# First pair of weights used whole in float32, and token-tiled projections and experts, in an eight-core attention and mixture-of-experts kernel

## The chip, the cores and the metric

The kernel runs on the 8 cores of one Trainium2 chip, four on each of its two dies. Each core computes one sequence of the batch with the same weights. Nothing is exchanged between cores. The metric is the device time of the slowest core in microseconds.

## The reference

Each sequence is 256 tokens of 256 features. Two blocks follow each other; each ends in a layer norm and a residual sum.

```python
x = x + _layernorm(attn(_layernorm(x)))        # block 0
x = x + _layernorm(ffn(_layernorm(x)))         # block 1
# attn: 16 heads of 128
q, k, v = x @ wq, x @ wk, x @ wv               # 256 -> 16*128 each
scores = rms_norm(q) @ rms_norm(k).T ; out = (softmax(scores) @ v) @ wo
# ffn: layer norm with weights, 16 heads of 128 with biases,
#      rotary embedding, causal mask, softmax, wo; h = x + a
# then 4 experts, the best 2 per token weighted:
raw = softmax(x @ w_gate); top_vals, top_idx = top_k(raw, 2); w = softmax(top_vals)
hmid = gelu(x @ we1 + be1); eout = hmid @ we2 + be2
m = sum over experts of comb * eout ;  return h + m
```

## The kernel before

Everything is written out by hand: each of the five queues (TensorE `pe`, VectorE `dve`, ScalarE `act`, GpSimd `pool`, SyncE `sp`) has its own list of calls, and the order on an engine is the order of that list. Semaphores join them.

The work comes in units V = 0 to 7, four heads each. Units 0 to 3 are block 0, units 4 to 7 block 1. A unit's weights are four pairs of 512 KB (numbered p = 4V + m, m = 0 query, 1 key, 2 value, 3 output), and pairs 32 to 35 are the experts. Pairs of m < 3 are SPLIT: the pair is loaded into one of four `w_stage` buffers, `w_high` gets it rounded to fp32r (ScalarE, or VectorE for a few), and `w_low` gets the rest (`start_w_low` on VectorE for the first five, GpSimd's `split_low` after). A projection is then three passes over fp32r operands, high by high, low by high and high by low. Other pairs are PLAIN: they are loaded into one of five `w_whole` buffers and multiplied in float32. `load_pair(p)` waits until the pair four places back in SPLIT is split; `load_plain` waits until its slot is free.

`project(V, i)` makes one bank of 512 columns. In block 0, and for i = 4 and 5 (values) in block 1, a matmul has 128 tokens as the stationary side and 512 weight columns moving: 6 matmuls. For i < 4 in block 1 it has 128 weight columns stationary and all 256 tokens moving: 12 matmuls (`by_column`). It signals `proj_done`.

At the passage between the blocks, `transpose_x(n, t)` transposes the normalised tile t of 128 tokens, `xT_first` (VectorE) and `xT_second` (ScalarE) copy its two halves to `xT_full`, and `xT_high` and `xT_low` split it. `keep_warm` issues matmuls on zeros. The first projections of unit 4 come in the order of FIRST_ORDER, (4,4), (4,0), (4,1), (4,2), (4,3), (4,5). For each query or key bank `add_bias` (ScalarE) writes `biased`, `swap_halves` (two DMAs on SP) exchanges its partition halves into `swapped`, and VectorE does the rotary embedding: `rotate_a` on `biased`, `rotate_b` on `swapped`, `rotate_sum` adds them. Two rotated banks release the scores of two heads.

At the end, `gate_logits(t)` makes the gate, `expert_in(e)` the first product of an expert over all 256 tokens, `gelu(e)` its activation, `expert_out(e, t)` the second product for one tile, and `bias_terms` adds be2. VectorE adds them up (`add_expert`) and does the last norm.

Of the kernel before, what the change touches and what calls it, by code (L numbers as in the profile page):

```python
# [21 lines left out]
ACT = mybir.ActivationFunctionType  # L22
# [35 lines left out]
def build(nc, x, weights, pack, bo, be2, out):  # L58
# [3 lines left out]
    with ExitStack() as ctx:  # L62
# [84 lines left out]
        ps_in = ps_proj  # L147
# [13 lines left out]
        w_in, whole_in = sems("w_in", STAGES), sems("whole_in", WHOLE)  # L161
# [19 lines left out]
        h0_biased = sem("h0_biased")  # L181
        xn_ready, xT_done, xT_full_done, xT_high_done, xT_ready = (
# [31 lines left out]
        def landed(p):  # L214
            if p in SPLIT:
                return w_in[stage(p)], 16 * (SPLIT.index(p) // STAGES + 1)
            return whole_in[PLAIN.index(p) % WHOLE], 16 * (PLAIN.index(p) // WHOLE + 1)
# [18 lines left out]
        def split_waits(engine, p):  # L236
# [3 lines left out]
            if n >= 0:  # L240
                V, m = n // 3, n % 3
# [4 lines left out]
        def _(sp):  # L246
# [10 lines left out]
            def load_plain(p):  # L257
                n = PLAIN.index(p)
                if n >= WHOLE:
                    wait_out(sp, n - WHOLE)  # L260
# [3 lines left out]
            def load_constants():  # L264
                sp.dma_start(packed[:, P:], pack[:, P:]).then_inc(pack_in, 16)
                sp.dma_start(bo_sb[:], bo.partition_broadcast(P)).then_inc(bo_in, 16)
                sp.dma_start(be2_sb[:], be2).then_inc(be2_in, 16)
# [17 lines left out]
            load_pair(0)  # L285
# [3 lines left out]
            load_constants()  # L289
# [6 lines left out]
            load_plain(15)  # L296
            load_pair(13)
# [133 lines left out]
        def _(act):  # L431
# [17 lines left out]
            def xT_second(n, t):  # L449

                act.wait_ge(xT_done[t], n + 1)
                act.activation(xT_full[:, 1, t * P:(t + 1) * P], ps_proj[t][:, 0:P], ACT.Identity,
                               scale=ln_sb[:, n - 1, 0, 1:2], bias=ln_sb[:, n - 1, 1, 1:2]).then_inc(xT_full_done[t], 1)

# [90 lines left out]
            def gelu(e):  # L545
                act.wait_ge(h1_done, e + 1)
                for ic in range(2):
                    last = act.activation(gelu_all[:, e, ic * T:(ic + 1) * T], ps_in[e % 2][:, ic * T:(ic + 1) * T], ACT.Gelu,
# [9 lines left out]
            start_w_high(0)  # L558
            xT_high(0, 0)
            xT_high(0, 1)  # L560
# [179 lines left out]
        def _(dve):  # L740
# [70 lines left out]
            def xT_first(n, t):  # L811

                dve.wait_ge(xT_done[t], n + 1)
                dve.tensor_scalar(xT_full[:, 0, t * P:(t + 1) * P], ps_s[t][:, 0:P],
# [169 lines left out]
            start_w_low(0)  # L984
# [270 lines left out]
        def _(pe):  # L1255
# [496 lines left out]
```

## Time and profile before

| | before |
|---|---|
| median of 3 runs | 212.74 us |
| lowest and highest run | 211.06 and 227.91 us |
| profiled execution, own time | 211.7 us |
| span of its slowest core (core 2) | 209.9 us |
| spans of the 8 cores | 206.0 to 209.9 us |
| mean granted TensorE clock, by core | 0.988 to 0.998 |
| PE busy | 192.7 us, 92% |
| DVE, ACT, POOL busy | 150.8, 132.3 and 78.2 us |

The span is from the first to the last instruction of the slowest core; 1.8 us of the execution's own time lie outside it. A matmul in float32 shows as two records in the trace (x16 there are 8 matmuls), one in fp32r as one record. Both show as f32 in the rows; the operands tell them apart (`w_high`, `w_low`, `xT_high`, `qkT_*`, `v_high`, `probsT_high` are fp32r).

### The profile page before, as it was taken

The page shows a single profiled execution, that of the slowest core. Times are in us where ns is not written, and L with a number is a line of the kernel's source. Part 1 is how long each engine was busy: PE and PEld are TensorE (multiplying, and loading weights), DVE is VectorE, ACT ScalarE, POOL GpSimd, SP SyncE. Part 2 cuts the span into 40 slices and gives each one's busy share as a digit, 9 for nine tenths or more (in the row PEclk, how much of TensorE's full clock was granted, in tenths as well). Part 3 has the DMA queues.
Part 4 walks back from the last instruction along what each step waited for, and adds up shares of the span by engine and source line. Part 5 has one row for each costly group of instructions (what it writes and reads, how often), then busy time and mean ns, then how long its engine had stood idle before and what let it go on. Part 6 is the DMA issues. An engine that isn't in the chain of part 4 may idle for free.

```text
span 209.9 us, 3865 instructions; the slowest of 8 cores (206.0 to 209.9 us)
## 1 busy us (share of the span) xinstructions
PE 192.7 (92%) x1188; PEld 171.2 (82%) x1188; DVE 150.8 (72%) x421; ACT 132.3 (63%) x434; POOL 78.2 (37%) x72
## 2 busy tenths in 40 slices
PE   1998998899999999999899969999999999989990
PEld 1876786699998899999799858998998878878870
DVE  1477796879788966964847989796998983154374
ACT  2479876788799976771183956959873776343200
POOL 0226395192697480073463270315360020025002
PEclk9999999999999999999999988999999999999999
DMA  4994485445023742004507666565204802300001
GB/s 93 278 216 170 92 215 199 147 156 200 2 101 103 218 181 103 2 0 142 162 19 162 167 154 205 158 189 153 53 8 92 249 0 103 103 2 3 0 0 50
DMA packets 13389, 24.42 MB, mean 116 GB/s; under 512 B 1204, under 2 KB 1976, under 8 KB 13368
## 3 DMA queue, kind: packets, MB, share of 16 engines
q1 hardware_dynamic: 13224, 24.10, 39.6%
q8 instruction: 10, 0.16, 0.3%
q14 instruction: 11, 0.09, 0.1%
q10 hardware_dynamic: 144, 0.07, 0.1%
HBM read 19.70 MB, written 0.26 MB: 95 GB/s over the span
## 4 chain that ended last, share of the span: by engine, by line
PE 65%; DMA 12%; DVE 9%; issue 5%; ACT 4%; SPq 2%; POOL 1%; DVEq 0%; POOLq 0%
PE ps_proj L1306 11%; DMA w_stage<-in_weights 10%; PE ps_proj L1302 7%; PE ps_proj L1396 6%; PE ps_y L1396 6%; PE ps_tr L1360 5%; PE ps_o L1376 5%; PE ps_s L1343 4%; PE ps_s L1339 3%; PE ps_proj L1419 3%; PE ps_tr L1261 3%; PE ps_tr L1325 3%; PE ps_o L1380 2%; DMA swapped<-biased 2%; DVE probs L908 2%
## 5 line engine op out<-in xcount | busy, mean ns | idle before, releaser
L354 POOL TENSOR_TENSOR w_low<-w_stage,w_high 128x1024 fp32r<-128x1024 f32 x19 | 47.8, 2532 | 52.0 <-ACT w_high L441 47.3
L908 DVE TENSOR_SCALAR probs<-probs,inv_sum 128x256 f32<-128x256 f32 (+1 forms) x64 | 20.4, 367 | 0.4
L361 POOL TENSOR_TENSOR rstd<-var_eps,minus_half 128x1 f32<-128x1 f32 (+1 forms) x10 | 6.2, 621 | 35.4 <-DVE var_eps L765 35.4
L1306 PE MATMUL ps_proj<-w_high,xT_high 128*128 128x512 f32 x52 | 18.5, 437 | 0.2 <-DVE qk_rows L858 0.2
L1396 PE MATMUL ps_y<-w_whole,oT 128*128 128x256 f32 x64 | 17.4, 379 | 0.0
L441 ACT ACTIVATE w_high<-w_stage 128x1024 fp32r<-128x1024 f32 x15 | 15.6, 1066 | 2.6 <-DMA w_stage<-in_weights 2.6
L1360 PE MATMUL ps_tr<-packed,probs 128*128 128x128 f32 x112 | 16.2, 274 | 1.1 <-DVE probs L908 1.1
L1261 PE MATMUL ps_tr<-zeros 128*128 128x128 f32 x90 | 12.8, 300 | 4.6 <-DVE zeros L742 4.6
L1306 PE MATMUL ps_proj<-w_low,xT_high 128*128 128x512 f32 x52 | 16.7, 404 | 0.3 <-DVE w_low L825 0.3
L367 POOL TENSOR_TENSOR rstd_qk<-meansq,minus_half_qk 128x4 f32<-128x4 f32 x16 | 16.2, 1013 | 1.3
L872 DVE TENSOR_TENSOR qk_rows<-biased,packed 128x512 f32<-128x512 f32 x16 | 14.3, 904 | 3.2 <-ACT biased L479 2.6
L1306 PE MATMUL ps_proj<-w_high,xT_low 128*128 128x512 f32 x52 | 16.5, 399 | 0.0
L1261 PEld LDWEIGHTS ps_tr<-zeros 128*128 128x128 f32 x90 | 12.3, 215 | 4.7 <-DVE zeros L742 4.6
L502 ACT ACTIVATE probs<-probs,neg_max 128x128 f32<-128x128 f32 (+1 forms) x32 | 14.2, 450 | 2.5 <-DVE neg_max L895 2.5
L1396 PE MATMUL ps_proj<-w_whole,oT 128*128 128x256 f32 x64 | 15.6, 379 | 0.0
L502 ACT ACTIVATE probs<-ps_s,neg_max 128x256 f32<-128x256 f32 x32 | 14.8, 481 | 0.8 <-DVE neg_max L888 0.8
L1360 PEld LDWEIGHTS ps_tr<-packed,probs 128*128 128x128 f32 x112 | 13.0, 141 | 2.5 <-DVE probs L908 1.7
L491 ACT ACTIVATE squares<-ps_proj 128x128 f32<-128x128 f32 x56 | 14.7, 295 | 0.6 <-PE ps_proj L1306 0.2
L841 DVE SCALAR_TENSOR_TENSOR qkT_low<-ps_tr,qk_root_sb,qkT_high 128x512 fp32r<-128x512 f32 x16 | 11.7, 744 | 4.5 <-ACT qkT_high L469 4.4
L883 DVE TENSOR_TENSOR qk_rows<-qk_rows,swapped 128x512 f32<-128x512 f32 x16 | 14.7, 936 | 0.2
L1339 PE MATMUL ps_s<-qk_rows 128*128 128x128 f32 (+1 forms) x64 | 12.7, 338 | 1.9 <-DVE neg_max L895 1.9
L895 DVE CUSTOM_DVE_ANT_0 probs<-ps_s,mask_sb 128x128 f32<-128x128 f32 (+1 forms) x32 | 9.9, 351 | 5.0 <-issue 4.9
(185 smaller groups left out, 524.8 us busy)
## 6 DMA issues: line engine op xcount, KB each, us to landing
w_stage<-in_weights SPq DMA_DIRECT2D x24, 512.0 KB, 6.6
w_whole<-in_weights SPq DMA_DIRECT2D x12, 512.0 KB, 4.9
swapped<-biased SPq DMA_DIRECT2D x32, 128.0 KB, 2.3
packed<-in_pack SPq DMA_DIRECT2D x1, 357.0 KB, 11.2
x<-in_x SPq DMA_DIRECT2D x2, 128.0 KB, 3.4
out<-final SPq DMA_DIRECT2D x2, 128.0 KB, 1.8
bo_sb<-in_bo SPq DMA_DIRECT2D x1, 128.0 KB, 11.7
packed<-in_pack ACTq DMA_DIRECT2D x1, 64.0 KB, 3.4
```

The lines of the kernel that those rows point to most:

```text
L354: pool.tensor_tensor(w_part[1][:, slot(p)], w_stage[:, stage(p)], w_part[0][:, slot(p)].bitcast(F32), ALU.subtract).then_inc(w_split, 1)
L367: pool.tensor_tensor(rstd_qk[:, i], meansq[:, i], minus_half_qk[:], ALU.pow).then_inc(rstd_qk_done, 1)
L441: act.activation(w_part[0][:, slot(p)], w_stage[:, stage(p)], ACT.Copy).then_inc(w_high_done[0], 1)
L491: last = act.activation(squares[:, i % 2, hh * D:(hh + 1) * D], proj_bank(V, i)[:, hh * D:(hh + 1) * D], ACT.Square, accum_out=sumsq[:, i, ...
L502: last = act.activation(probs[:, hd, t, 0:n], src, ACT.Exp, scale=1.0 if layer(U) == 0 else -1.0, bias=neg_max[:, hd, t:t + 1], accum_out= ...
L883: dve.tensor_tensor(qkT_pair(i), qkT_pair(i), swapped[:, i].rearrange("p (h t) -> p h t", h=2), ALU.add).then_inc(rot_done, 1)
L908: last = dve.tensor_scalar(probs[:, hd, t, 0:n], probs[:, hd, t, 0:n], inv_sum[:, hd, t:t + 1], None, ALU.mult)
L1261: pe.matmul(ps_tr[0][:, 0:P], zeros[:], zeros[:], start=True, stop=True)
L1306: last = pe.matmul(proj_bank(V, i)[:], xT_part[a][:, c, (i % 2) * P:(i % 2 + 1) * P], w_cols(4 * V + m, c * GW, GW, w), start=(n == 0), st ...
L1339: last = pe.matmul(ps_s[hd % 2][:, t * T:t * T + n], qkT_full[:, 0, hd, t * P:(t + 1) * P], qkT_full[:, 1, hd, 0:n], start=(t == 0), stop= ...
L1360: last = pe.transpose(ps_tr[hd % 2][:, k * T + q * P:k * T + (q + 1) * P], probs[:, hd, q, k * P:(k + 1) * P], ident_sb)
L1396: last = pe.matmul(dst, oT[:, U % 2, hd, t * P:(t + 1) * P], w_plain(4 * U + 3, hd * E, E), start=first, stop=(U % HALF == HALF - 1 and hd ...
```

## The change

Pair 0 leaves SPLIT and becomes the first PLAIN pair. Its two halves of 256 KB are loaded by separate DMAs (`load_first`), ScalarE copies the transposed input whole to `xT_full` (`xT_whole`), and `project_first` makes the banks (0,0) and (0,1) with two float32 matmuls each in place of six in fp32r. `start_w_high(0)` and `start_w_low(0)` are gone. The constants `bo` and `be2` are loaded later. Pair 5 no longer waits for a buffer. The slots of the later loads move by one, and their waits are for the same work as before.

In the second and third `transpose_x` both halves go to `ps_s[0]` and `ps_s[1]`, so the second tile waits until the first is copied. The banks (4,0) to (4,3) are made by `project_tile`: all four for tile 0, then all four for tile 1, in matmuls of 128 moving columns. `expert_in` is made by tile as well, in four banks, tile 0 of all experts first. `gate_logits` waits for both tiles, and `bias_terms` for all four gelus. No other calls change place on PE; GpSimd's list is the same.

```diff
-SPLIT = [p for p in range(4 * NU) if p % 4 != 3]
+SPLIT = [p for p in range(1, 4 * NU) if p % 4 != 3]
-START = (0, 1, 2, 4, 5)
+START = (1, 2, 4, 5)
-        ps_in = ps_proj
+        ps_in = [*ps_proj, ps_tr[1], ps_o]
+            def load_first(c):
+                sp.dma_start(w_whole[:, 0, c * GW:(c + 1) * GW], weights[c]).then_inc(first_in[c], 16)
...
             load_x(1)
-            load_pair(0)
+            load_first(0)
+            load_first(1)
             load_pair(1)
             load_pair(2)
             load_pair(4)
-            load_constants()
+            load_pack()
             load_pair(5)
...
             load_plain(15)
+            load_bo()
+            load_be2()
...
+            def xT_whole(t):
+                act.wait_ge(xT_done[t], 1)
+                act.activation(xT_full[:, :, t * P:(t + 1) * P], ps_s[t][:, 0:NE * P].rearrange("p (c t) -> p c t", c=NE),
+                               ACT.Copy).then_inc(xT_whole_done[t], 1)
...
                 if n:
                     pe.wait_ge(exp_done, 4 * NG * n)
+                    if t:
+                        pe.wait_ge(xT_full_done[0], 2 * n)
                 for c in range(NE):
-                    dst = ps_proj[t][:, 0:P] if n and c else ps_s[t][:, c * P:(c + 1) * P]
+                    dst = ps_s[c][:, 0:P] if n else ps_s[t][:, c * P:(c + 1) * P]
...
+            def project_first(i):
+
+                for c in range(NE):
+                    if c == 0:
+                        pe.wait_ge(xT_whole_done[i], 1)
+                    pe.wait_ge(first_in[c], 16)
+                    last = pe.matmul(proj_bank(0, i)[:], xT_full[:, c, i * P:(i + 1) * P], w_plain(0, c * GW, GW),
+                                     start=(c == 0), stop=(c == NE - 1))
+                last.then_inc(proj_done, 1)
...
+            def project_tile(V, i, t):
+
+                pe.wait_ge(xT_high_done[t], 2)
+                if i == 1 and t == 0:
+                    pe.wait_ge(y_summed[1], 1)
+                pe.wait_ge(*split_of(4 * V + i % 2))
+                n = 0
+                for a, w in PASSES:
+                    if a == 1 and n == 8:
+                        pe.wait_ge(xT_ready[t], 2)
+                    for hh in range(2):
+                        for c in range(NE):
+                            last = pe.matmul(proj_bank(V, i)[:, hh * T + t * P:hh * T + (t + 1) * P],
+                                             w_cols(4 * V + i % 2, c * GW + (2 * (i // 2) + hh) * D, D, w),
+                                             xT_part[a][:, c, t * P:(t + 1) * P], start=(t == 0 and n == 0),
+                                             stop=(a == 1 and c == NE - 1), skip_group_check=True)
+                            n += 1
+                if t == NT - 1:
+                    last.then_inc(proj_done, 1)
...
             def gate_logits(t):
-                pe.wait_ge(xT_full_done[t], 4)
+                pe.wait_ge(xT_full_done[0], 4)
+                pe.wait_ge(xT_full_done[1], 4)
...
+                if t == NT - 1:
+                    last.then_inc(h1_done, 1)
...
                 pe.wait_ge(be2_in, 16)
+                pe.wait_ge(gelu_done, NX)
```

On ScalarE at the start of the program, the rows from its table load on; `ps_s0` and `ps_s1` hold the transposed input, `w_in0` to `w_in3` are the landings of the weights. Before:

```order
L462 ACTIVATE xT_high<-ps_s0 128x2x128 [waits xT_done0]
L462 ACTIVATE xT_high<-ps_s1 128x2x128 [waits xT_done1]
L437 ACTIVATE w_high<-w_stage 128x1024 [waits w_in1]
L437 ACTIVATE w_high<-w_stage 128x1024 [waits w_in2]
L491 ACTIVATE squares,sumsq<-ps_proj0 128x128 [waits proj_done]
L491 ACTIVATE squares,sumsq<-ps_proj0 128x128 x3
L437 ACTIVATE w_high<-w_stage 128x1024 [waits w_in3]
```

and after, on the same engine:

```order
L471 ACTIVATE xT_full<-ps_s0 128x2x128 [waits xT_done0]
L481 ACTIVATE xT_high<-ps_s0 128x2x128 [waits xT_done0]
L471 ACTIVATE xT_full<-ps_s1 128x2x128 [waits xT_done1]
L481 ACTIVATE xT_high<-ps_s1 128x2x128 [waits xT_done1]
L451 ACTIVATE w_high<-w_stage 128x1024 [waits w_in0]
L451 ACTIVATE w_high<-w_stage 128x1024 [waits w_in1]
L510 ACTIVATE squares,sumsq<-ps_proj0 128x128 [waits proj_done]
L510 ACTIVATE squares,sumsq<-ps_proj0 128x128 x3
L451 ACTIVATE w_high<-w_stage 128x1024 [waits w_in2]
```

The `w_high` of pair 0, which stood ahead of these rows, gives way to two copies to `xT_full`; the `w_high` of pair 4 still stands behind the squares of bank (0,0).

On PE at the passage, the banks (4,0) to (4,3), which are `ps_proj0`, `ps_proj1`, `ps_o` and `ps_tr0`. Before:

```order
L1302 MATMUL ps_proj0<-xT_high,w_high 128x256 x4
L1302 MATMUL ps_proj0<-xT_high,w_low 128x256 x4
L1302 MATMUL ps_proj0<-xT_low,w_high 128x256 x4
L1302 MATMUL ps_proj1<-xT_high,w_high 128x256 x4
L1302 MATMUL ps_proj1<-xT_high,w_low 128x256 x4
L1302 MATMUL ps_proj1<-xT_low,w_high 128x256 x4
```

and after, from the third bank of tile 0 to the first of tile 1:

```order
L1351 MATMUL ps_o<-xT_high,w_high 128x128 x4
L1351 MATMUL ps_o<-xT_high,w_low 128x128 x4
L1351 MATMUL ps_o<-xT_low,w_high 128x128 x4
L1351 MATMUL ps_tr0<-xT_high,w_high 128x128 x4
L1351 MATMUL ps_tr0<-xT_high,w_low 128x128 x4
L1351 MATMUL ps_tr0<-xT_low,w_high 128x128 x4
L1351 MATMUL ps_proj0<-xT_high,w_high 128x128 x4
L1351 MATMUL ps_proj0<-xT_high,w_low 128x128 x4
L1351 MATMUL ps_proj0<-xT_low,w_high 128x128 x4
```

A bank that was finished by 12 matmuls in a row is finished by its second group of 12, with three other banks' groups between.

On PE at the experts, `v_full_49` holds the gelus. Before:

```order
L1407 MATMUL ps_s0<-packed,xT_full 128x4 [waits xT_full_done1]
L1407 MATMUL ps_s0<-packed,xT_full 128x4
L1419 MATMUL ps_proj0<-xT_full,w_whole 128x256 [waits xT_full_done1,xT_full_done0,whole_in3]
L1419 MATMUL ps_proj0<-xT_full,w_whole 128x256 x3
L1419 MATMUL ps_proj1<-xT_full,w_whole 128x256 [waits xT_full_done1,xT_full_done0,whole_in4]
L1419 MATMUL ps_proj1<-xT_full,w_whole 128x256 x3
L1428 MATMUL ps_y<-w_whole,v_full_49 128x256 [waits gelu_done]
```

and after, from the third expert of tile 0 on:

```order
L1467 MATMUL ps_tr1<-xT_full,w_whole 128x128 [waits xT_full_done0,whole_in1]
L1467 MATMUL ps_tr1<-xT_full,w_whole 128x128 x3
L1467 MATMUL ps_o<-xT_full,w_whole 128x128 [waits xT_full_done0,whole_in2]
L1467 MATMUL ps_o<-xT_full,w_whole 128x128 x3
L1467 MATMUL ps_proj0<-xT_full,w_whole 128x128 [waits xT_full_done1,whole_in4]
L1467 MATMUL ps_proj0<-xT_full,w_whole 128x128 x3
L1467 MATMUL ps_proj1<-xT_full,w_whole 128x128 [waits xT_full_done1,whole_in0]
L1467 MATMUL ps_proj1<-xT_full,w_whole 128x128 x3
L1478 MATMUL ps_y<-w_whole,v_full_49 128x256 [waits gelu_done]
```

The first expert's bank is finished, and so its gelu released, after five groups in place of one.

## Rows read from the trace of the kernel before

**Rows 1.** The page: span, and busy time (share of span) of PE.

```profile
span 209.9 us, 3865 instructions; the slowest of 8 cores (206.0 to 209.9 us)
PE 192.7 (92%) x1188; PEld 171.2 (82%) x1188; DVE 150.8 (72%) x421; ACT 132.3 (63%) x434; POOL 78.2 (37%) x72
```

**Rows 2.** Chain of waits, start stage: start us, us, what.

```profile
3.15 10.92 DMA w_stage<-in_weights
14.09 0.98 ACT w_high L437
...
23.57 9.59 DMA w_stage<-in_weights
```

**Rows 3.** Timeline of PE, start: start, us, instruction, [idle before <- releaser].

```profile
9.72 0.73 PE L1306 MATMUL ps_proj<-w_high,xT_high 128*128 128x512 f32 x2
...
20.99 1.06 PE L1325 MATMUL ps_tr<-packed,qk_rows 128*128 128x128 f32 x8 [0.90 <-DVE qk_rows L858]
```

**Rows 4.** Chain of waits at the passage between the blocks.

```profile
104.81 1.41 PE ps_tr L1306 x6
106.22 2.90 PE ps_proj L1302 x24
...
109.14 0.85 ACT biased L479 x2
...
110.51 3.82 DMA swapped<-biased
```

**Rows 5.** Timeline of PE, passage: the two stretches in which it idles.

```profile
116.63 0.74 PE L1302 MATMUL ps_proj<-xT_high,w_high 128*128 128x256 f32 x4 [0.40 <-ACT biased L479]
...
122.96 2.05 PE L1339 MATMUL ps_s<-qk_rows 128*128 128x128 f32 x8 [1.88 <-DVE neg_max L895]
```

**Rows 6.** Timeline of DVE, passage, two rotate_sum.

```profile
118.16 0.69 DVE L883 TENSOR_TENSOR qk_rows<-qk_rows,swapped 128x512 f32<-128x512 f32 x1
...
119.56 2.69 DVE L883 TENSOR_TENSOR qk_rows<-qk_rows,swapped 128x512 f32<-128x512 f32 x1
```

**Rows 7.** Timeline of POOL, same place.

```profile
119.31 5.16 POOL L354 TENSOR_TENSOR w_low<-w_stage,w_high 128x1024 fp32r<-128x1024 f32 x2 [7.31 <-ACT w_high L441]
```

**Rows 8.** Timeline of PE, gate_logits(1): two windows, ending after its first and third record.

```profile
188.60 0.27 PE L1407 MATMUL ps_s<-packed,xT_full 128*128 128x4 f32 x1 [0.75 <-ACT xT_full L452]
188.60 0.50 PE L1407 MATMUL ps_s<-packed,xT_full 128*128 128x4 f32 x3 [0.75 <-ACT xT_full L452]
```

**Rows 9.** Chain of waits: float32 matmuls of 128 and of 256 columns.

```profile
98.77 3.57 PE ps_tr L1261 x32
...
180.57 3.46 PE ps_proj L1396 x16
```

**Rows 10.** Core 2 by stretches: us, busy of PE, PEld, DVE, ACT, POOL, granted clock, DMA.

```profile
125.00:126.00 1.00, 1.00 (x4) 0.80 (x3) 0.94 (x8) 0.00 (x0) 0.00 (x0) 0.50 0.76 174
```

**Rows 11.** Timeline of PE, core 2: project(6,0), the next column projection.

```profile
128.72 0.64 PE L1302 MATMUL ps_proj<-xT_high,w_high 128*128 128x256 f32 x4
```

**Rows 12.** Timeline of PE, core 4: the same stretch from scores(4,2) to project(6,0).

```profile
123.93 1.55 PE L1339 MATMUL ps_s<-qk_rows 128*128 128x128 f32 x8 [1.89 <-DVE neg_max L895]
...
128.08 0.64 PE L1302 MATMUL ps_proj<-xT_high,w_high 128*128 128x256 f32 x4
```

**Rows 13.** Chain of waits, experts and tail.

```profile
186.71 1.28 ACT L543
...
188.60 0.61 PE ps_s L1407 x4
189.21 3.56 PE ps_proj L1419 x16
...
203.78 0.48 DVE h L964
```

**Rows 14.** Timeline of ACT, gelu(0).

```profile
191.08 0.84 ACT L548 ACTIVATE v_full<-ps_proj,packed 128x256 f32<-128x256 f32 x2 [2.53 <-PE ps_proj L1419]
```

More of the change, by code:

```diff
@@ L1277, in project @@
                 m = i % 2 if by_column else i // 2
-                tiles = range(NT) if by_column else (i % 2,)
                 if V % NG == 0:
-                    for t in tiles:
-                        pe.wait_ge(xT_high_done[t], layer(V) + 1)
+                    pe.wait_ge(xT_high_done[i % 2], layer(V) + 1)
                 else:
@@ L1296, in project @@
                     if V % NG == 0 and a == 1:
-                        for t in tiles:
-                            pe.wait_ge(xT_ready[t], layer(V) + 1)
+                        pe.wait_ge(xT_ready[i % 2], layer(V) + 1)
                     for hh in range(2 if by_column else 1):
@@ L1409, in gate_logits, with expert_in @@
                 last.then_inc(logits_done, 1)
-            def expert_in(e):
+            def expert_in(e, t):
                 pe.wait_ge(*landed(4 * NU + e))
-                for t in range(NT):
-                    pe.wait_ge(xT_full_done[t], 4)
-                if e >= 2:
-                    pe.wait_ge(gelu_done, e - 1)
+                pe.wait_ge(xT_full_done[t], 4)
+                if e == 1 and t == 0:
+                    pe.wait_ge(y_summed[1], 2)
                 for ic in range(2):
                     for c in range(NE):
-                        last = pe.matmul(ps_in[e % 2][:, ic * T:(ic + 1) * T], w_plain(4 * NU + e, c * IM + ic * P, P), xT_full[:, c],
-                                         start=(ic == 0 and c == 0), stop=(c == NE - 1), skip_group_check=True)
-                last.then_inc(h1_done, 1)
+                        last = pe.matmul(ps_in[e][:, ic * T + t * P:ic * T + (t + 1) * P], w_plain(4 * NU + e, c * IM + ic * P, P),
+                                         xT_full[:, c, t * P:(t + 1) * P], start=(t == 0 and ic == 0 and c == 0),
+                                         stop=(c == NE - 1), skip_group_check=True)
+                if t == NT - 1:
+                    last.then_inc(h1_done, 1)
             def expert_out(e, t):
@@ L1453, in _ @@
             keep_warm(1)
-            project(0, 0)
-            project(0, 1)
+            project_first(0)
+            project_first(1)
             project(0, 2)
@@ L1578, in _ @@
             project(4, 4)
-            project(4, 0)
-            project(4, 1)
-            project(4, 2)
-            project(4, 3)
+            project_tile(4, 0, 0)
+            project_tile(4, 1, 0)
+            project_tile(4, 2, 0)
+            project_tile(4, 3, 0)
+            project_tile(4, 0, 1)
+            project_tile(4, 1, 1)
+            project_tile(4, 2, 1)
+            project_tile(4, 3, 1)
             project(4, 5)
@@ L1688, in _ @@
             gate_logits(1)
-            expert_in(0)
-            expert_in(1)
+            expert_in(0, 0)
+            expert_in(1, 0)
+            expert_in(2, 0)
+            expert_in(3, 0)
+            expert_in(0, 1)
+            expert_in(1, 1)
             expert_out(0, 1)
```

34 lines of the change are left out of this document (20 added, 14 removed).

## The prediction

> **What bounds the kernel now.** I read the page first, then the chain of waits from front to back, then the timeline of each engine where the chain leaves PE. PE is busy 92% of a span of 209.9 us [rows 1], so nearly everything that adds PE time adds to the end, and a change can gain only where PE waits. The change touches three places.
>
> At the start the chain is not PE's. It is the fourth pair of weights: issued at 3.15 us, it lands 10.92 us later, and ScalarE's `w_high` of pair 4 starts on it at 14.09 [rows 2]. Behind that on ScalarE stand the squares of banks (0,1) to (0,3), from which the norms and the first `transpose_qk` follow; PE reaches that transpose early and idles 0.90 us [rows 3].
>
> At the passage PE runs without a gap from project(4,4) (104.81 + 1.41 = 106.22) into the column projections [rows 4]: the second tile's input is there before PE asks for it. A bank takes 12 matmuls, and 24 take 2.90 us [rows 4], 0.121 us each, 1.45 us a bank. The end of bank (4,1) at 106.22 + 2.90 = 109.12 then sets the chain: bias 0.85 us, a swap DMA of 3.82 us [rows 4], then the rotary embedding on VectorE. PE waits twice for what comes of it, 0.40 us before project(5,2) and 1.88 us before scores(4,2) [rows 5]. After that the chain is mostly PE's.
>
> At the experts the chain is PE without a gap. It starts at 188.60, where gate_logits(1) has waited for `xT_second` behind a table load of 1.28 us on ScalarE, and leaves PE for the tail at 203.78 [rows 13].
>
> **The start: about 0.** Removed are a `w_high` on ScalarE and a `w_low` on VectorE; ScalarE gains two copies. PE may start somewhat before its 9.72 [rows 3]. But what stands last is the landing of pair 4. The same 2 MB of weights go ahead of it in the queue, in one more DMA, and the constants and pair 5 stand behind it. So `w_high` of pair 4 starts at about 14.1 as before, with all that follows. On PE the two banks cost 4 float32 matmuls of 512 columns. Eight of 256 take 3.46 us [rows 9], 0.43 each, so 0.865 each here and 3.46 in all, for 12 in fp32r at 1.41/6 = 0.235 [rows 4], 2.82: 0.64 us more on PE. The earlier start and the 0.90 us of idle at 20.99 [rows 3] cover it; uncovered it would show as up to 0.7. The next chain link, the load that is issued at 23.57 and takes 9.59 us [rows 2], waits for the split of pair 5, whose place is unchanged. If pair 4 is a little earlier, up to 0.5 us is gained. I take 0, between -0.5 and +0.7.
>
> **The passage: 5.4 us.** No wait is taken away, as PE had none there. The column work becomes 96 matmuls of 128 columns in place of 48 of 256. The trace has no fp32r matmul of 128 columns. If only columns counted, each would cost half of 0.121, 0.060. If the loading of the stationary side sets a floor, it is more, and the trace shows such a floor in float32: after the first of gate_logits' records (4 columns wide) ends at 0.27 us, the third ends at 0.50 [rows 8], 0.115 us for each, while 32 records of 128 columns take 3.57 us [rows 9], 0.112 each. A record of 4 columns is no shorter than one of 128, and both carry a 128x128 load. A load as large stands before every fp32r matmul. The upper end for one pass is the 0.121 of the 256-column matmul itself, which carries the same load. I take 0.115, nearest to the row with the fewest columns: 12 x 0.115 = 1.38 us a group of 12.
>
> The Trainium skill's page "TensorE: Matmul & The Clock Gate", section "LDWEIGHTS (loading the stationary operand)", puts a load at its column count over 1.2 GHz, 107 ns for 128, whatever moves afterwards; the 0.115 of rows 8 agrees. The same page's section "Back-to-back issue gap" gives an isolated matmul N/2.4 + 2.5 ns, 56 ns for 128 columns; by that the work would cost no more than before, which is the second rival below.
>
> Now the order. Before, bank (4,1) was done two banks after 106.22. Now it is done after six groups: four of tile 0, then (4,0) and (4,1) of tile 1. That is 6 x 1.38 = 8.28 us against 2.90, 5.4 us later. ScalarE's bias, SP's swaps and VectorE's whole list (its `rotate_a` of (4,0) stands first and waits) move by this. So do ScalarE's bias of (5,0), which waits for the first `rotate_sum`, and `w_high` of pair 24 behind it, on which GpSimd waits. PE itself is at project(5,2) 8 x 1.38 - 4 x 1.45 = 5.2 us later than before, so it still finds its bias 0.4 + 0.2 us late. Both waits of rows 5 stay, and PE resumes at scores(4,2) 5.4 us late. Behind it PE is full and makes nothing good. By 0.110 or 0.121 it would be 5.0 or 5.8.
>
> **The experts: 1.1 us.** Their waits start where they did, since both gate_logits now wait for both tiles. The second `transpose_x` waits for `xT_first`, but `xT_second` still stands behind the table load, 186.71 + 1.28 [rows 13], which covers that. gate_logits(0), which ran in PE's idle time, now stands on the path: 4 records of 0.11, 0.44 us. `expert_in` is the same columns in twice the records: 32 matmuls, 64 records x 0.112 = 7.17 us for 32 records x 0.216 (3.46/16 [rows 9]) = 6.92, or 0.25 more. gelu(0) comes after five groups of 0.89 instead of one expert. The gates end at about 189.65 and five groups at 194.1; gelu takes 0.84 [rows 14] until about 195.1, when PE, one group further, has just ended: 0.1 us of wait. `bias_terms` waits for gelu(3), behind the copy of the combination weights and gelu(2) on ScalarE: about 200.95 against 200.65 at which PE comes to it, 0.3 us. Queued behind are the last four expert_out, and for them VectorE's sums. Sum 0.44 + 0.25 + 0.1 + 0.3 = 1.1, between 0.6 (both waits hidden) and 1.5. The tail behind is unchanged. The later `bo` and `be2` cost nothing: SP issues them before a wait of some 10 us, and they are used at the end.
>
> **Sum.** 0 + 5.4 + 1.1 = 6.5 us on the profiled execution's own 211.7 (209.9 of span, 1.8 outside): **218.2 us**. The median of 212.74 is 1.0 above that execution, with one run far off among three, so I stay with 211.7 as base. The case's own bounds are 211.7 + 5.0 + 0.6 - 0.5 = 216.8 and 211.7 + 5.8 + 1.5 + 0.7 = 219.7.
>
> **Rivals.**
>
> *The clock falls in the thinner stretch.* After the 1.88 us wait core 2 runs some 3.4 us at a granted 0.50, the 1.2 GHz level [rows 10]; core 4, with the same wait, doesn't. From scores(4,2) to project(6,0) core 2 needs 128.72 - 122.96 = 5.76 us [rows 5, 11], core 4 4.15 [rows 12]: the fall costs 1.6 us. The new stretch is 11 us of a kind of matmul that this trace doesn't have, followed by both waits. If the slowest core falls once more or for longer, 1.6 to 3.3 us are added: **220.6**, at 2.4. Against it: most cores keep the full clock through the waits, as core 4 does.
>
> *Columns set the price.* At 0.060 us a matmul a group is 0.72 us, PE's work is as before, but bank (4,1) is still done six groups after 106.22: 4.35 against 2.90, 1.45 us late. With the experts 211.7 + 1.5 + 1.1 = **214.3**. For it: in fp32r 256 columns take 0.121 and 512 take 0.235, so columns do count there. Against it: rows 8.
>
> *Not slower: the port collision dissolves.* A `rotate_sum` takes 0.69 us, but the one of (4,3) 2.69 [rows 6]; it starts within GpSimd's `w_low` of two pairs [rows 7] and gets through only between them. That is 2.0 us ahead of PE's wait of 1.88. If the shifted order separates the two, 2.0 us are gained and, with a shorter wait, the 1.6 of the clock too. It outweighs the rest if 6 groups cost less than 2.9 + 3.6 - 1.1 = 5.4 us, that is under 0.075 us a matmul; at 0.060 the time is 211.7 + 1.5 + 1.1 - 3.6 = **210.7**. Against it: GpSimd's work is released through the same `rotate_sum`, so both shift alike.
>
> *Narrow fp32r loses its single pass.* A float32 matmul of 128 columns costs two records, 0.223 us [rows 9]. At that price a group is 2.68, eight are 21.4 against 5.8, PE comes 15.6 us late to project(5,2) and the waits of rows 5 are mostly eaten: 211.7 + 13.3 + 1.1 = **226.1**. Nothing in the trace speaks for it.
>
> **How the numbers follow.** Chances: forecast 0.61, clock 0.11, columns 0.14, collision 0.07, lost pass 0.07. The range leaves out the last two and little besides: 213.3 (columns, with the start's 0.5 and half of the experts' slack off) to 221.8. Two per cent, about what a measurement of this kernel can tell from no change, is 4.2 us, so slower by more begins at about 216. That holds nearly all of the forecast, the clock and the lost pass: 0.75. Within 2% are the columns, the collision and the low end of the forecast: 0.23. Faster by over 2% needs several of the gains at once: 0.02.
>
> **What the profile will show.** `project_tile`'s 96 matmuls in about 11.0 us, 0.115 each; 5.8 would be the columns rival, 21 the lost pass. The first bias of block 1 starts 6 us after project(4,4) ends or later, and the swap of bank (4,1) 9 us after it. `w_high` of pair 4 starts at 14.1, within 0.5. The 2.69 us `rotate_sum` and both PE waits stay. gelu(0) starts near 194 if the passage is subtracted, 3 us later than the 191.08 of rows 14. I am wrong if PE waits at the passage for something that this trace doesn't show, or if pair 4 lands early because `bo` no longer follows it in the queue.

## The result

The changed kernel took **234.53 us** (median of four runs, 231.85 to 235.03), the kernel before beside it 218.49 (211.06 to 227.91, four runs): a ratio of 1.108, interval 1.096 to 1.119, slower. (Ratios here leave out runs in which part of the chip alone was slowed.) I had said 218.2, 213.3 to 221.8. The direction was right, the size was not.

The profiled execution took 234.31 us. Its page, where rows 1 stood before: span, busy time of PE, and the granted clock in 40 slices.

```profile
span 231.8 us, 4023 instructions; the slowest of 8 cores (228.9 to 231.8 us)
PE 219.7 (95%) x1264; PEld 197.8 (85%) x1264; DVE 146.2 (63%) x420; ACT 133.8 (58%) x435; POOL 76.5 (33%) x72
...
PEclk9988888888888888888888888888889999997998
```

PE is busy for 27 us more, while the edits add 76 records. The row of the clock says why. The slowest core, 5, by stretches (us, busy of PE, PEld, DVE, ACT, POOL, granted clock, DMA share, GB/s):

```profile
10.00:15.00 5.00, 5.00 (x16) 3.04 (x15) 2.87 (x3) 4.00 (x12) 0.69 (x2) 0.93 0.95 311
15.00:50.00 35.00, 34.19 (x182) 29.65 (x181) 26.94 (x51) 28.16 (x116) 19.60 (x21) 0.81 0.54 148
...
170.00:175.00 5.00, 5.00 (x34) 4.79 (x34) 4.97 (x8) 4.12 (x11) 3.23 (x1) 0.85 0.00 0
175.00:205.00 30.00, 29.55 (x177) 26.05 (x176) 18.56 (x77) 14.93 (x54) 2.47 (x3) 1.00 0.34 98
205.00:210.00 5.00, 3.79 (x29) 3.47 (x28) 1.64 (x6) 2.30 (x4) 0.69 (x2) 0.91 0.02 3
210.00:215.00 5.00, 5.00 (x36) 5.00 (x35) 2.47 (x18) 0.12 (x1) 2.62 (x2) 0.75 0.00 0
```

All eight cores fall to 0.81 at 13 to 15 us and return at 173 to 174; in the profile of before none does. Core 5 also falls to 0.50 at 209, after the wait ahead of the gates. The chain of waits at the start, answering to [rows 2]:

```profile
3.06 8.98 DMA w_stage<-in_weights
...
13.12 1.03 ACT squares L510 x8
14.15 0.55 ACT w_high L451
...
23.53 9.94 DMA w_stage<-in_weights
```

`w_high` of pair 4 starts at 14.15, the predicted time by another path: what stands last ahead of it is no longer the landing of pair 4 but ScalarE's squares of bank (0,0). The passage, answering to [rows 4], and then the gates and the first experts, answering to [rows 13], in the chain:

```profile
114.68 1.58 PE ps_tr L1334 x6
116.26 3.14 PE ps_proj L1351 x24
119.40 1.60 PE ps_o L1351 x12
121.00 1.60 PE ps_tr L1351 x12
122.60 3.20 PE ps_proj L1351 x24
```

```profile
205.63 1.28 ACT L562
...
207.62 1.03 PE ps_s L1456 x8
208.65 3.12 PE ps_proj L1467 x16
...
225.65 0.48 DVE h L984
```

A narrow matmul takes 0.133 us (3.20/24); times 0.81 that is 0.108. The waits of [rows 5] are gone: PE has no gap from 114 us to past 165.

### The profile page after: what moved, and what is told of

Read it like the earlier page. It is cut to its first block, busy times and chain, and to the rows that moved or that the text cites. A ratio compares the mean times of both kernels' runs of the same rounds, so it can differ in the third digit from the quotient of the medians.

```text
span 231.8 us, 4023 instructions; the slowest of 8 cores (228.9 to 231.8 us)
## 1 busy us (share of the span) xinstructions
PE 219.7 (95%) x1264; PEld 197.8 (85%) x1264; DVE 146.2 (63%) x420; ACT 133.8 (58%) x435; POOL 76.5 (33%) x72
## 4 chain that ended last, share of the span: by engine, by line
PE 73%; DMA 8%; DVE 6%; ACT 5%; issue 3%; SPq 1%; POOL 1%; DVEq 0%; POOLq 0%; ACTq 0%
PE ps_proj L1334 11%; PE ps_proj L1330 8%; DMA w_stage<-in_weights 8%; PE ps_proj L1444 6%; PE ps_y L1444 6%; PE ps_tr L1408 5%; PE ps_o L1424 5%; PE ps_s L1391 4%; PE ps_s L1387 4%; PE ps_tr L1280 3%; PE ps_proj L1351 3%; PE ps_tr L1373 3%; PE ps_o L1428 2%; PE ps_proj L1467 2%; DVE probs L928 2%
## 5 line engine op out<-in xcount | busy, mean ns | idle before, releaser
L368 POOL TENSOR_TENSOR w_low<-w_stage,w_high 128x1024 fp32r<-128x1024 f32 x19 | 46.2, 2444 | 62.8 <-ACT w_high L455 58.1
L892 DVE TENSOR_TENSOR qk_rows<-biased,packed 128x512 f32<-128x512 f32 x16 | 12.6, 796 | 12.1 <-ACT biased L498 9.9
L1444 PE MATMUL ps_y<-w_whole,oT 128*128 128x256 f32 x64 | 19.7, 420 | 0.0
L1408 PE MATMUL ps_tr<-packed,probs 128*128 128x128 f32 x112 | 18.2, 299 | 0.9 <-DVE probs L928 0.9
L1280 PE MATMUL ps_tr<-zeros 128*128 128x128 f32 x90 | 13.9, 317 | 4.1 <-DVE zeros L762 4.1
L1444 PE MATMUL ps_proj<-w_whole,oT 128*128 128x256 f32 x64 | 17.2, 408 | 0.0
L1280 PEld LDWEIGHTS ps_tr<-zeros 128*128 128x128 f32 x90 | 13.4, 232 | 4.2 <-DVE zeros L762 4.1
L1408 PEld LDWEIGHTS ps_tr<-packed,probs 128*128 128x128 f32 x112 | 14.5, 152 | 2.4 <-DVE probs L928 1.5
L1444 PEld LDWEIGHTS ps_proj<-w_whole,oT 128*128 128x128 f32 x64 | 12.5, 207 | 1.7
L867 DVE TENSOR_TENSOR probsT_low<-ps_tr,probsT_high 128x512 fp32r<-128x512 f32 x16 | 10.5, 684 | 5.4 <-ACT probsT_high L531 5.2
## 6 DMA issues: line engine op xcount, KB each, us to landing
packed<-in_pack SPq DMA_DIRECT2D x1, 357.0 KB, 10.4
```

The source lines that it names most:

```text
L368: pool.tensor_tensor(w_part[1][:, slot(p)], w_stage[:, stage(p)], w_part[0][:, slot(p)].bitcast(F32), ALU.subtract).then_inc(w_split, 1)
L892: dve.tensor_tensor(qkT_pair(i), biased[:, i].rearrange("p (h t) -> p h t", h=2), rope(0), ALU.mult).then_inc(rot_a_done, 1)
L1280: pe.matmul(ps_tr[0][:, 0:P], zeros[:], zeros[:], start=True, stop=True)
L1408: last = pe.transpose(ps_tr[hd % 2][:, k * T + q * P:k * T + (q + 1) * P], probs[:, hd, q, k * P:(k + 1) * P], ident_sb)
L1444: last = pe.matmul(dst, oT[:, U % 2, hd, t * P:(t + 1) * P], w_plain(4 * U + 3, hd * E, E), start=first, stop=(U % HALF == HALF - 1 and hd ...
```

## The experiments

Where an edit is a part of the change or its reversal, the part's diff stands above; the diffs here are shortened to the calls that change. "Full" is a core whose mean granted clock over its span is 0.95 or more. A core that falls at the start ends near 0.86, and costs its run some 15 us, as the slowest core is the time.

**First chip: one part at a time.** e1 has the start alone, e3 the passage alone, e4 the experts alone, e2 all but the start.

> The kernel before with the start alone changed: pair 0 whole, loaded in halves, two float32 matmuls of 512 columns per bank, later bo and be2. The changed kernel ran its cores at a granted 0.81 from about 14 us to about 174 us, in four of four executions on nearly all cores. Theory A (the float32 banks at the start bring the clock down): mean clocks of 0.86 on most cores in nearly every execution, 224 us or more, the fall at 13 to 15 us. Theory B (the fall comes from the passage or the experts, or from the chip on the day and not from the change): clocks of 0.98 and above as often as in the kernel before, and 211 to 213 us where the clock holds.

> The changed kernel with its start put back: pair 0 split in high and low as before, the old loads. Passage and experts by token tile stay. Theory A: the clock holds at 0.98 and above as often as in the kernel before, and the time is the kernel before plus 5.4 for the passage and 1.1 for the experts, 218 us. Theory B: 0.86 on most cores as in the changed kernel, 232 us or more.

> The kernel before with the passage alone changed: transposes into two banks with the second tile behind the copies of the first, banks (4,0) to (4,3) by token tile in matmuls of 128 columns, both gate_logits behind both tiles. Where the clock holds: 96 matmuls of about 0.115 us, 5.4 us for the passage and 0.4 for the gates, 217.5 us. Theory A: clock as in the kernel before. If the thinner matmuls bring the clock down: 0.81 or 0.50 from the passage on, in more executions than before.

> The kernel before with expert_in alone by token tile in four banks, bias_terms behind the last gelu, gate_logits as before. The first estimate was 0.25 for the records and 0.4 for the two waits, 0.7 us in all: 212.4 us where the clock holds. Theory A: clock as in the kernel before.

Before: 227.16 us (226.05 to 227.87, 17 runs), with a fallen core in every run. e1: 227.68, ratio 1.002 [0.999, 1.005]. e2: 235.60, 1.039 [1.031, 1.047]. e3: 234.10, 1.029 [1.023, 1.035]. e4: 229.91, 1.011 [1.006, 1.015]. At a lowered clock the passage and the experts add up, 2.9 + 1.1 = 4.0% against the 3.9% of e2, and the start adds 0.2. e1 gave theory A's clocks and times and e2 theory B's, but as the kernel before falls here too, neither decides anything, and I took the fall for the chip's. That was half the truth: 20 of its 136 core spans were full, and none of e1's 96.

**Second chip: the changed kernel again, and three rivals.**

> The changed kernel itself, beside the kernel before in the same chip's rounds. Theory A (the 234.5 against 218.5 of the first comparison is mostly the clock: the granted clock is 0.81 over the first 170 us in every core of one kernel's runs and only in some of the other's; at one clock the edits add up to what the single ones gave, start 0.2%, passage 2.9%, experts 1.1%): a ratio of 1.035 to 1.047 where both have the lowered clock. Theory B (the three edits together cost more than their sum): a ratio above 1.06 here too.

> The kernel before with one thing changed: each of the 48 fp32r matmuls of 256 columns of the by-column projections of project(4,0) to (4,3) is issued as two of 128 columns, tile 0 and tile 1 one behind the other; banks are finished in the order of before, and start and experts are as before. Theory A (the price of the passage is that of 48 more matmuls, each no cheaper than one of 256 columns; the order of the groups adds nothing where PE has no wait left): 48 x 0.133 = 6.4 us at a granted 0.81, less up to 0.9 us of the wait ahead of scores(4,2), so 5.5 to 6.4 us and a ratio of 1.024 to 1.028, as far as the passage alone (1.029). Theory B (what counts is that bank (4,1) is closed after six groups in place of two, and all that follows the bias and the swap comes late): this kernel closes it after two groups of twice the length, 3.2 us later, and a ratio of 1.010 to 1.015.

```diff
-matmul(bank[:, hh * T:(hh + 1) * T], w_cols(...), xT_part[a][:, c])
+for t in range(NT):
+    matmul(bank[:, hh * T + t * P:hh * T + (t + 1) * P], w_cols(...),
+           xT_part[a][:, c, t * P:(t + 1) * P])
```

> The kernel before with the same instructions, but the transposed input of the first block is multiplied by zero as it is copied (its low part is the difference of the copy with itself), so that queries, keys, values and scores of the first block are zeros; the second block works on ordinary numbers. The output is therefore not the reference's. Theory A (the fall of the granted clock to 0.81 at 13 to 14 us goes with what the matmuls move, the numbers themselves): the clock stays at 1.00 through the first block, until about 100 us, and may fall to 0.81 in the second; the time is 6 to 8 us below the kernel before. Theory B (the fall goes with the density of PE's work alone): 0.81 from 14 us on as before, and the same time within 1%.

```diff
-activation(xT_part[0][..], src, Copy)
+activation(xT_part[0][..], src, Copy, scale=1.0 if n else 0.0)
```

> The changed kernel with more of the idle matmuls on zeros ahead of the gates, 3 in place of 2 ahead of the last transpose and 5 in place of 2 behind it, into a bank that nothing reads; they fill the 0.37 and 0.83 us in which PE waits there. Theory A (the clock rival of the prediction is at work at the experts: one core or two of a run fall to the half level behind this wait, and the slowest core is one of them): no core falls to 0.50 there, no core's mean clock is below 0.855, and the time is 1.3 to 2.5 us below that of the changed kernel in this job. Theory B (the half level has another cause, or costs nothing that the tail does not cover): the same time as the changed kernel within 0.5 us, with falls to 0.50 as before.

```diff
-keep_warm(2); transpose_x(2, 1); keep_warm(2); gate_logits(0)
+keep_warm(3); transpose_x(2, 1); keep_warm(5); gate_logits(0)
```

Before: 226.57 us (210.88 to 236.29, 17 runs), 98 of 136 core spans full, all eight in 3 runs. e5: 234.93 (6 runs), none of 48 full; ratio 1.102 [1.095, 1.110]. My theory A had a clause, "where both have the lowered clock", and the chip did not grant it: the ratio is above theory B's 1.06, but the changed kernel falls where the kernel before mostly does not. As nothing but the start part differs before 13 us, the start became the suspect. e7: 211.62 us, all eight full in 9 of 10 runs (the tenth took 234.97, with four fallen cores): with zeros in the first block the fall nearly goes away, even though the second block has ordinary numbers. Theory A of e7 holds in the clock. Its "may fall in the second" did not happen in the nine, so they gain 15.0 us on the median of the kernel before and not 6 to 8.

e6: 247.18 us (226.53 to 248.18, 8 runs), 48 of 64 core spans full, all eight in 2 runs; ratio 1.069 [1.049, 1.090], unclear. It was my error: the edit caught the by-column projections of all four groups of block 1, 192 more matmuls where I had costed 48. Its full cores took 224.4 us against 207.6, 16.8 us for 192, or 0.088 each after the waits that they eat; its chain shows 5.31 us for 48 of them, 0.111 each. It gives the price and leaves the order of the groups open.

e8: 232.67 us (6 runs) against 234.42 for five of e5's runs, 1.8 us less, within theory A's 1.3 to 2.5. (e5's sixth run, 241.92, had four cores near 0.817, a much longer fall, and would make it 2.3.) No core's mean clock in e8 is below 0.855, where 9 of the 40 core spans of those five are. The falls behind this wait are of two kinds, though: to 0.50 at 209 us on core 5 of the changed kernel's profile, to 0.81 once more at 215 us on cores 6 and 7 of e5's. e8's profile has neither, and how the 1.8 us divide between them stays open. It is the prediction's clock rival, in another place and wider than I had drawn it.

**Third chip: what in the start does it.**

> The kernel with the start part alone, once more, because in the second comparison all 48 core spans of the changed kernel had the lowered clock, while 98 of 136 of the kernel before did not, on one chip, and because the fall comes at 13 to 14 us, before anything but the start differs. Theory A (the start part makes the fall to 0.81 certain: two banks of float32 matmuls of 512 columns without a gap from 9.2 us on): all cores of all runs at a mean clock of about 0.86, spans 223 to 227 us, whatever the kernel before does; where the runs of before keep the full clock in most cores its cores are 16 us shorter. Theory B (the fall belongs to the chip and the moment): the share of cores at full clock is as in the kernel before, within a third.

> The changed kernel without its start part (passage and experts as changed, start as before). Theory A (only the start part brings the early fall): the share of cores at full clock is as in the kernel before in this job, and such cores take 207.7 + 3.2 + 1.5 = 212.4 us; the cores at 0.81 take 230.4. Theory B (the passage or the experts have a part in it): clearly fewer cores at full clock than in the kernel before, though the fall is at 14 to 17 us in every core that has it.

> The start part alone, with the copy that feeds its eight float32 records multiplied by zero (so banks (0,0) and (0,1) come out as zeros and the output is not the reference's); every instruction and wait is as in the start part. Theory A (it is the numbers that these float32 matmuls move that bring the fall): the share of cores at full clock is that of the kernel before or above it. Theory B (it is the gapless issue, or the earlier start of PE): all cores at 0.86, as with the start part.

```diff
-activation(xT_full[..], ps_s[t][..], Copy)
+activation(xT_full[..], ps_s[t][..], Copy, scale=0.0)
```

> The kernel before with three idle calls on zeros (6 records, about 0.66 us) between its first four banks, 2 us in all, against the 0.9 us in which PE waits at 21 us. Theory A (the fall goes with how thickly matmuls on real numbers stand in the first 5 to 7 us): more cores at full clock than in the kernel before, such cores at 207.7 + 1.1 = 208.8 us, and a lower median if all eight keep it. Theory B (it does not matter at that grain): the same share of cores, and 1.1 us more in each.

```diff
-project(0, 0); project(0, 1); project(0, 2); project(0, 3)
+project(0, 0); keep_warm(3); project(0, 1); keep_warm(3); project(0, 2); keep_warm(3); project(0, 3)
```

Before: 212.68 us (211.07 to 234.64, 23 runs), all eight full in 16 runs. e9: 227.20 us, 2 of 48 core spans full, ratio 1.070 [1.064, 1.075]. e11: 211.20 us, all eight full in 11 of 12 runs, ratio 0.997 [0.994, 1.001]. Both issue the same instructions; core 5 of e9 and then of e11 by stretches:

```profile
10.00:15.00 5.00, 5.00 (x17) 2.96 (x16) 3.09 (x4) 4.35 (x15) 1.23 (x2) 0.97 0.99 297
15.00:100.00 85.00, 84.95 (x476) 76.72 (x475) 62.27 (x128) 66.19 (x240) 42.67 (x41) 0.81 0.37 112
```

```profile
5.00:15.00 10.00, 10.00 (x44) 7.88 (x43) 4.43 (x10) 5.15 (x16) 2.04 (x4) 1.00 0.90 269
15.00:100.00 85.00, 83.07 (x527) 73.49 (x526) 66.09 (x142) 65.61 (x243) 45.66 (x43) 1.00 0.40 126
```

The zeros are the stationary side; the 512 weight columns that move are the same. No matmul reads the two banks before the transpose at 20.60 us, and the fall has come by then. So what brings the fall is the numbers that the eight float32 records multiply, on top of what follows them. e12 kept all eight cores full in 12 of 12 runs: 212.45 us, 210.91 to 214.29, ratio 0.998 [0.995, 1.001]. The timeline of PE on its core 2 shows what was put in:

```profile
10.91 0.62 PE L1306 MATMUL ps_proj<-w_high,xT_low 128*128 128x512 f32 x2
11.38 0.83 PE L1261 MATMUL ps_tr<-zeros 128*128 128x128 f32 x6
11.96 0.71 PE L1306 MATMUL ps_proj<-w_high,xT_high 128*128 128x512 f32 x2
```

e10: 233.62 us (216.74 to 240.52), all eight full in 2 of 8 runs; its full cores took 211.8, the others 231.0, near theory A's 212.4 and 230.4. But 2 of 8 is fewer than 16 of 23, and so are 48 of 64 full core spans than 164 of 184, as theory B said, though its first 100 us are those of before; in its profile the fall comes at 16 to 17 us. Whether that is chance stays open.

**The parts at full clock, on the spread start.**

> The kernel before with its first four banks spread by idle calls on zeros, as before. Theory A (spreading takes the early fall away on other chips too): all or nearly all core spans at full clock, 208.5 us each, 211 to 213 us in all, in this job also; where the kernel before has a fallen pair of cores in many runs (226 to 228 us) the median is 6% below it. Theory B (the twelve runs were one chip's luck): falls in some cores of most runs as in the kernel before.

> The changed kernel, with idle calls on zeros between its first matmuls: two calls (4 records) between the two of each float32 bank, three calls behind each of the first three banks, 2.9 us in all with a PE that starts 0.4 us earlier. Theory A (spreading takes the fall away here too): most cores at full clock, 212.4 us each + 1 to 2 for the idle calls, and a time of 217 to 219 us in runs where all keep it, in place of 234.9. Theory B (float32 matmuls of 512 columns bring the fall however they are spread at this grain): all cores at 0.86, 235 to 237 us.

```diff
 project_first: matmul(c == 0)
+keep_warm(2)
 project_first: matmul(c == 1)
...
-project_first(0); project_first(1); project(0, 2)
+project_first(0); keep_warm(3); project_first(1); keep_warm(3); project(0, 2); keep_warm(3)
```

> The spread start with the passage part of the change, the experts as before, against the spread start alone in the same job, at full clock in both. Theory A (the prediction's: both PE waits stay): 5.0 to 5.8 us more. Theory B (the waits of rows 5 are eaten by the later PE): 96 matmuls of 0.1115 against 48 of 0.121 are 4.9 us more PE work, less 0.4 and up to 1.88 of waits, so 2.6 to 3.5 us more, with no wait ahead of project(5,2) and scores(4,2) in the trace.

> The spread start with project(4,0) to (4,3) alone issued as twice the matmuls of 128 columns, tile by tile within each pair, banks finished in the order of before. Theory A (the price of the narrow matmuls is all there is): as the spread passage within 0.5 us. Theory B (the order of the groups costs or gains by itself, since bank (4,1) is closed two groups earlier here, after 4 x 1.34 us in place of six): 1 to 2.7 us apart from the spread passage.

These ran on the third chip again, so e13 repeats e12 and does not try another chip. e16's edit is e6's, for group 4 alone. Before: 213.06 us, all eight full in 11 of 17 runs. e13: 212.56, in 12 of 12. e14: **219.52** (218.66 to 223.07), in 6 of 6, ratio 1.033 [1.028, 1.037]. e15: 217.92, in 6 of 6, ratio 1.028 [1.023, 1.032]. e16: 216.35, in 5 of 6, ratio 1.020 [1.014, 1.026]. Theory A of e14 holds in the clock, 0.5 us above its range in time, and the changed kernel costs 7.0 us more than e13.

e15 costs 5.4 us more than e13, the number of its theory A and by neither theory's mechanism. First the timelines of PE, DVE and POOL on core 2 of e13: both waits and the long `rotate_sum` of [rows 5 to 7].

```profile
115.24 0.74 PE L1302 MATMUL ps_proj<-xT_high,w_high 128*128 128x256 f32 x4 [0.61 <-ACT biased L479]
121.56 1.55 PE L1339 MATMUL ps_s<-qk_rows 128*128 128x128 f32 x8 [1.88 <-DVE neg_max L895]
...
118.16 2.69 DVE L883 TENSOR_TENSOR qk_rows<-qk_rows,swapped 128x512 f32<-128x512 f32 x1
...
117.91 5.15 POOL L354 TENSOR_TENSOR w_low<-w_stage,w_high 128x1024 fp32r<-128x1024 f32 x2 [7.48 <-ACT w_high L441]
```

The same on core 1 of e15, which stands equally at the passage (104.61 against 104.62 us):

```profile
107.24 1.34 PE ps_o L1348 x12
...
121.56 0.69 DVE L899 TENSOR_TENSOR qk_rows<-qk_rows,swapped 128x512 f32<-128x512 f32 x1
...
121.74 5.12 POOL L365 TENSOR_TENSOR w_low<-w_stage,w_high 128x1024 fp32r<-128x1024 f32 x2 [11.86 <-ACT w_high L452]
```

GpSimd's `w_low` now starts 0.18 us behind the `rotate_sum`, not 0.25 ahead of it, and the `rotate_sum` takes 0.69 us. The long `rotate_sum` is gone in all eight cores of e15, and so are both waits, and when the scores end that the two waits had held up (123.11 and 125.08) this core has lost 2.0 us. Then other cores lose more. The chain of waits on core 7 of e15:

```profile
127.27 2.06 SPq L282
...
129.38 0.58 SPq L282
...
130.00 0.57 SPq L256
...
130.62 7.34 DMA w_stage<-in_weights
...
137.99 1.06 ACT w_high L452
...
139.12 2.35 POOL w_low L365
...
141.61 1.62 PE ps_proj L1331 x6
```

On the timelines of core 7 of e13 (first line) and of e15:

```profile
125.34 1.62 SPq L254 DMA_DIRECT2D w_stage<-in_weights  x3
...
130.00 1.63 SPq L256 DMA_DIRECT2D w_stage<-in_weights  x3
```

A weight load (L256) stands in SP's queue behind the swaps of the biased banks (L282), which are now late: it comes 4.7 us later than in e13. It is issued at 130.0, lands at 138.0, and PE waits 2.60 us for its `w_low`. Four cores of e15 wait there, 0.94 to 2.60 us, and none of e13.

Over the eight cores the stretch from the first column projection to the second gate is 3.8 us longer in e15 than in e13 (84.9 against 81.1, means). By rows that is 96 x 0.1115 - 48 x 0.121 = 4.9, less 2.0 of old waits and plus 0.9 of the new one (means). Behind the gates come another 0.9: gate_logits(0), which stands behind the wait in e15, and two cores that fall to 0.50. That makes 4.7 us in the mean core; that the slowest core collects the worst of each, and so 5.4, is argued and not shown.

e16 waits for the same `w_low` in five cores, 0.71 to 1.38 us (mean 0.6), and its stretch is 84.5 us: 4.9 - 2.0 + 0.6 = 3.5 longer than e13's, 0.4 short of e15's. In time e16 is 1.6 us below e15, which is theory B's 1 to 2.7 and not theory A's 0.5. But only 0.4 of it lies in the passage, where width is all but everything, and B's reason, the order of the groups, does not carry it. The rest lies mostly behind the gates (1.0 in the mean core), whose old order e16 keeps.

The experts in the chain of core 2 of e13, then of core 1 of e14:

```profile
185.59 0.61 PE ps_s L1407 x4
...
200.77 0.48 DVE h L964
```

```profile
190.04 1.03 PE ps_s L1458 x8
191.07 1.89 PE ps_proj L1469 x16
...
206.44 0.48 DVE h L984
```

15.18 us and 16.40: the experts cost 1.2 at full clock.

e14's 7.0 us have a third part. Its cores reach the first column projection at 107.0 us in the mean, those of e13 at 105.6. e14 has four more idle calls than e13, 0.9 us, so up to 0.9 of the 1.4 belong to the spreading and not to the change; its float32 banks also take more of PE. Its stretch up to the gates is 3.8 us longer, as in e15. From the gates on it is 1.6 longer in the mean: the experts' 1.2, and on two cores a fall to 0.50.

**A fourth chip.**

> The kernel before with its first four banks spread, a third time. Theory A (the spread start takes the fall away whatever the chip): all eight cores at full clock in at least 9 of 10 runs, 211 to 213 us, however often the kernel before falls in this job; where that is in most runs, the median is 6% below it. Theory B (it only lowers the chance): fewer runs with a fallen core than in the kernel before, but some, and on a chip that falls readily most.

> The changed kernel with the spread start, again. Theory A: all cores at full clock in nearly all runs, 218.5 to 220.5 us. Theory B: its float32 matmuls of 512 columns are the heavier load, so on a chip on which the kernel before falls often this one still falls, 235 to 237 us in those runs.

Before: 212.48 us (210.93 to 233.70), all eight full in 13 of 17 runs. e17: 212.44, in 11 of 12, ratio 1.000 [0.997, 1.004]; the twelfth run took 224.51. e18: 220.41, in 6 of 6, ratio 1.040 [1.034, 1.047], within its theory A. e17 meets theory A's 9 of 10, but one fall is also what theory B allows, and the chip is not one that falls readily. The spread start is no lower in its median where the kernel before keeps its clock, but means over all runs are 212.4 against 217.2 (e12), 212.7 against 217.7 (e13) and 213.6 against 215.5 (e17). Neither spread kernel met a chip like the first, where the kernel before falls in every run; that it helps there was not shown.

## Why the prediction was wrong

**The base of the sum: failed.** I added 6.5 us to 211.7, an execution at full clock, and held the clock to be that of the profile before, with a fall to the half level as the only rival on the clock (0.11). The changed kernel runs at 0.81 over 160 us: of 34 runs with the start part on real numbers, its banks not spread (the first four, e1, e5, e8, e9), none had all eight cores full; of the 91 of the kernel before beside the experiments, 43 had. The cause is in the step that I costed at nothing, **the start: 0**. In PE time it was nothing (e1 1.002, where both fall), and `w_high` of pair 4 started at 14.15 against my 14.1, though not behind the landing that I had standing last. But the start put eight float32 records of 512 columns ahead of a gapless stretch, and where the kernel before keeps its clock that costs 14.5 us (e9), most of the 16.3 by which I was off. e9 against e11 shows that the numbers multiplied matter; e12 and e14 show that spreading takes the fall away (with e18, the changed kernel spread kept all cores full in 12 of 12 runs). One rival is the wait of 0.25 us for `w_low` at 10.4 us that PE loses. By itself it does not decide: core 3 of the profile of before lacks it and keeps its clock, and core 5 of e3 has it and is at 0.81 from 18 us on.

```profile
11.35 0.63 PE L1306 MATMUL ps_proj<-w_low,xT_high 128*128 128x512 f32 x2
```

```profile
10.37 0.73 PE L1331 MATMUL ps_proj<-w_low,xT_high 128*128 128x512 f32 x2 [0.26 <-DVE w_low L841]
```

Whether it is float32 as such that weighs, or the stretch without any gap, was not tried.

The granted 0.81 is a level that the trace of before does not have. The Trainium skill's page "TensorE: Matmul & The Clock Gate", section "Seeing it yourself", has a peak-current limiter that takes a whole die to 13/16 of the clock, 0.8125, once three of its cores run dense matmuls, and says that all-zero operands do not trip it. These runs agree on the level, 0.81, and on the data (e7, e11). They do not agree on the die: in the kernel before, of 68 dies with a fallen core, 36 had two fallen cores and two at full clock. Nor do they agree that three busy cores are enough: in 43 of the 91 runs of that kernel all eight cores kept the full clock.

**The sum itself: near.** e14 against e13 gives 7.0 us and e18 against e17 8.0, where I said 6.5, with up to 0.9 of idle calls in both; e14's 219.52 lies in my range. Its terms:
- Passage, 5.4 us: 5.4 by e15, from other parts, so that the two agree is luck. Right: a narrow matmul costs 0.1115 us at full clock (1.34/12; I took 0.115), so the columns rival (0.060) and the lost pass (0.223) fall; bank (4,1) closes 8.0 us after project(4,4), where I had 8.28. Wrong: "both PE waits stay". They went, because the later work met GpSimd's `w_low` in another order. I had held that against the collision rival ("both shift alike"). They shift nearly alike, but 0.4 us decides who comes first. So the 2.0 us of the collision rival (0.07) were gained, though not its price of a narrow matmul. In its place came a wait that I had not named, one of the signs that I gave for being wrong, though the swaps' delay was in my sum: the weight load that stands behind them on SP.
- Experts, 1.1 us: 1.2 by e14. In e4 the full cores take 209.0 against 207.7, 1.3 more; at the lowered clock e4 costs 1.1%, 2.4 us, with three cores of its profile at 0.50 behind the gates.
- The clock rival, 1.6 to 3.3 us for one more fall: 1.8 by e8, at the gates, not at the passage, and to either level.

## What to carry to other kernels

Before a sum is made on an all-core kernel, look at the spread of its runs: a 211 and a 228 of one kernel are two clocks, and an edit early in the program can decide which one is granted to everything behind it. Here eight float32 records on real numbers at the start lost 15 us where PE time said that nothing changed, and 2 to 3 us of idle calls on zeros between the first matmuls kept the clock in 58 of 60 runs. When a transfer is moved later in a queue, follow the weight loads queued behind it to their consumer.

## What the runs showed of the hardware

- The fall to 0.81 comes at 13 to 15 us in the kernels with the new start, at 16 to 19 in those with the old (e2, e3, e4, e10); it ends at 173 to 179 us in all of them, while PE is as busy as before (5.00 of 5.00 us), and can come once more at 214 to 217 (e2, e3, e5).
- It takes the cores in pairs, 0 and 1, 2 and 3, 4 and 5, 6 and 7: of the 48 runs of the kernel before with a fall, 21 had one pair fallen, 10 two, 9 three and 8 all four, and in no run of any kernel did a core fall without its neighbour.
- A `rotate_sum` on VectorE that starts within GpSimd's `w_low` takes 2.69 us, and 0.69 when it starts 0.18 us ahead of it (e13, e15).
- At 0.81 an fp32r matmul of 128 columns takes 0.133 us and one of 256 takes 0.134 (3.21/24 in e1); at full clock they take 0.1115 and 0.121.
